# A language-model tower on eight cores: row-maximum matmuls on one row tile each, issued between the other row tile's score matmuls, and value products in pairs

### What is the reference?

```python
h = W_eff[x]                                        # (4, 1024, 512)
# attention on layernorm(h): 32 query heads, 8 key/value heads, head size 16
q, k, v = x @ Wq, x @ Wk, x @ Wv
attn = softmax(einsum('bhqd,bhkd->bhqk', q, repeat(k, 4)) * 16 ** -0.5)
out = einsum('bhqk,bhkd->bhqd', attn, repeat(v, 4)) @ Wo
h = h + out
h = h + ffn(layernorm(h))                           # 512 -> 2048 -> 512, ternary weights
```

### What does the change do?

A unit now reads only the 48 rows of its own row tile; `q6` loses the axis of the row tile, and the zero fills of `q6` and `k6` are gone. The two scores of a tick are those of two key tiles on one row tile, the one that the tick's unit does not use, and they are issued in turn with the two halves of the unit. The values are weighed for two key tiles in a row, at the end of every second tick, after that tick's units and scores. The outputs are copied and turned one tick earlier, and two early feed-forward stages are put at other ticks.

```diff
-PV_LAG = 3
-SLOTS = PV_LAG + 1
-OUTPUTS_AT = PV_LAG - 1
-TURN_AT = OUTPUTS_AT + 1
+PV_LAG = 2
+SLOTS = 2 * PV_LAG
+OUTPUTS_AT = PV_LAG
+TURN_AT = OUTPUTS_AT
 def unit_place(u):
-    x, c = u % ROW_TILES, u // ROW_TILES
+    x, c = (u + LEAD) % ROW_TILES, u // ROW_TILES
-def step_order(k):
-    return ((k + 1) % ROW_TILES, k % ROW_TILES)
+def tick_items(k):
+    return [(k // 2 * 2 + h, 1 - k % 2) for h in range(2)]
+def item_of(k, x):
+    return 2 * (k // 2 * 2 + 1 - x) + k % 2
...
-            for piece in unfilled[1]:
-                pool.memset(piece, 0.0).then_inc(S.zeroed_late, 1)
...
-            for piece in unfilled[0]:
-                act.activation(piece, zero[:].broadcast_to(piece.shape), ACT.Copy).then_inc(S.zeroed, 1)
...
                 if k < STEPS:
-                    for x in step_order(k):
-                        exponentials(k, x)
+                    for kt, x in tick_items(k):
+                        exponentials(kt, x)
...
-                last = pe.matmul(banks[:, S1_BANKS[n % 2] + half, :], q6[:, x, g * TILE_HEADS + j, first:first + P],
-                                 k6[:, g, half * BANK:(half + 1) * BANK], start=True, stop=True)
+                rows = slice(x * TILE_ROWS, x * TILE_ROWS + PART_ROWS)
+                last = pe.matmul(banks[:, S1_BANKS[n % 2] + half, :], q6[rows, g * TILE_HEADS + j, first:first + P],
+                                 k6[rows, g, half * BANK:(half + 1) * BANK], start=True, stop=True)
...
             def weigh(k):
-                pe.wait_ge(S.exp, 2 * (k + 1))
+                pe.wait_ge(S.exp, item_of(k, 0) + 1)
...
             for k in range(-LEAD, STEPS + DRAIN):
                 unit = k + LEAD if k + LEAD < len(unit_of) else None
-                weighed = k - PV_LAG if PV_LAG <= k < STEPS + PV_LAG else None
-                late = weighed is not None and weighed % TB == 0
-                if weighed is not None and not late:
-                    weigh(weighed)
-                if unit is not None:
-                    unit_half(unit, 0)
-                    unit_half(unit, 1)
-                if 0 <= k < STEPS:
-                    for x in step_order(k):
-                        scores(k, x)
-                if late:
-                    weigh(weighed)
+                first = k - PV_LAG - 1
+                weighed = (first, first + 1) if 0 <= first < STEPS and k % 2 == 1 else ()
+                items = tick_items(k) if 0 <= k < STEPS else [None, None]
+                for half in range(2):
+                    if unit is not None:
+                        unit_half(unit, half)
+                    if items[half] is not None:
+                        scores(*items[half])
+                for step in weighed:
+                    weigh(step)
...
 EARLY_SCALAR = {...
-                STEPS - 1: "copy_xq_t 1, silu 0"}
+                STEPS - 1: "copy_xq_t 1",
+                STEPS + 2: "silu 0"}
 EARLY_VECTOR = {...
-                STEPS + 3: "dequantise_u 0"}
+                STEPS + 2: "dequantise_u 0"}
```

More of the change, by code:

```diff
@@ L131, in score_uses @@
         if k < STEPS:
-            for x in step_order(k):
-                at[("item", k, x)] = len(uses)
-                uses.append(("item", 2 * k + step_order(k).index(x)))
+            for kt, x in tick_items(k):
+                at[("item", kt, x)] = len(uses)
+                uses.append(("item", item_of(kt, x)))
         s = outputs_at(k, TURN_AT)
@@ L159, in attention_semaphores @@
     S.one = sem("ones_set")
-    S.zero = sem("zero_set")
     S.ident = sem("identity_ready")
@@ L188, in attention_semaphores @@
     S.part_st = [sem(f"qk_parts_stored{i}") for i in range(2 + QM)]
-    S.zeroed = sem("first_operands_zeroed")
-    S.zeroed_late = sem("other_operands_zeroed")
     S.ones = sem("max_scale_set")
@@ L280, in core_programs @@
         ones = sb("ones", [P, P])
-        zero = sb("zero", [P, 1])
         h = [M.h[:, t, :] if t < OT else M.attn[:, t - OT, :] for t in range(TB)]
@@ L340, in quantised @@
             return (M.w1q, M.w2q)[w][:].rearrange("p c n -> p (c n)")[:, c * W_COLS:(c + 1) * W_COLS]
[L344 to L348, removed]
         tensor_stages, scalar_stages, vector_stages, pool_stages = ffn
@@ L400, in load_queries @@
                         heads = slice(m * GROUPS * TILE_HEADS, (m + 1) * GROUPS * TILE_HEADS)
-                        sp.dma_start(q6[row:row + HD, x, heads], src).then_inc(S.q_load[m], 16)
+                        sp.dma_start(q6[row:row + HD, heads], src).then_inc(S.q_load[m], 16)
             def place_max(s):
@@ L412, in place_max @@
                     src = A.max_dram[s % 2, x * n:(x + 1) * n].rearrange("(r j a) b i -> r j (a b i)", r=MAX_ROWS, a=HT)
-                    sp.dma_start(q6[row:row + MAX_ROWS, x, g * TILE_HEADS:(g + 1) * TILE_HEADS,
+                    sp.dma_start(q6[row:row + MAX_ROWS, g * TILE_HEADS:(g + 1) * TILE_HEADS,
                                     half * HQ:(half + 1) * HQ], src).then_inc(S.max_ld[s % 2], 16)
-            sp.wait_ge(S.zeroed, len(unfilled[0]))
             sp.wait_ge(S.ones, 1)
@@ L423, in _ @@
             store_parts(2)
-            sp.wait_ge(S.zeroed_late, len(unfilled[1]))
             load_other_keys()
@@ L544, in clamp @@
                 return dve.tensor_scalar(out, ids, 0.0, float(VOCAB - 1), ALU.max, ALU.min)
-            dve.memset(zero[:], 0.0).then_inc(S.zero, 1)
             dve.memset(ones[:], 1.0).then_inc(S.one, 1)
@@ L628, in _ @@
                 low_part(i)
-            dve.wait_ge(S.zeroed, len(unfilled[0]))
             dve.wait_ge(S.k_sel, 1)
@@ L704, in _ @@
         def _(act):
-            act.wait_ge(S.zero, 1)
-            for piece in unfilled[0]:
-                act.activation(piece, zero[:].broadcast_to(piece.shape), ACT.Copy).then_inc(S.zeroed, 1)
             upper = slice(N_TRAIN, P)
@@ L758, in _ @@
             high_part(2)
-            act.wait_ge(S.zeroed, len(unfilled[0]))
             act.wait_ge(S.k_sel, 1)
@@ L768, in exponentials @@
             def exponentials(k, x):
-                item = 2 * k + step_order(k).index(x)
+                item = item_of(k, x)
                 if k >= SLOTS:
@@ L969, in scores @@
                 pe.matmul(score_bank(use), k6[rows, g, kt * P:(kt + 1) * P],
-                          q6[rows, x, g * TILE_HEADS:(g + 1) * TILE_HEADS, half * HQ:(half + 1) * HQ],
+                          q6[rows, g * TILE_HEADS:(g + 1) * TILE_HEADS, half * HQ:(half + 1) * HQ],
                           start=True, stop=True).then_inc(S.s2, 1)
@@ L1527, in lm_tower @@
         M.k6 = sb("k6", [P, KV_HEADS, SEQ], F16)
-        M.q6 = sb("q6", [P, ROW_TILES, KV_HEADS * TILE_HEADS, OWN], F16)
-        M.fo = M.q6[:, 0].rearrange("p n t -> p (n t)").bitcast(F32)[:, 0:OT * D].rearrange("p (t n) -> p t n", t=OT)
+        M.q6 = sb("q6", [P, KV_HEADS * TILE_HEADS, OWN], F16)
+        M.fo = M.q6[:, 0:OT * 2].rearrange("p n t -> p (n t)").bitcast(F32).rearrange("p (t n) -> p t n", t=OT)
         M.start = sb("start", [P, SEQ + 2 * D], BF16)
-        late_junk = M.q6[:, 1].rearrange("p n t -> p (n t)").bitcast(BF16).rearrange("p (t n) -> p t n", t=OT)
-        M.junk = [sb("junk", [P, INNER], BF16), M.start[:, 0:INNER]] + [late_junk[:, t, :] for t in range(2, OT)]
+        late_junk = M.q6[:, OT * 2:].rearrange("p n t -> p (n t)").bitcast(BF16).rearrange("p (t n) -> p t n", t=OT // 2)
+        M.junk = [sb("junk", [P, INNER], BF16), M.start[:, 0:INNER]] + [late_junk[:, t, :] for t in range(OT // 2)]
         core_programs(nc, attention_semaphores(nc, ctx), F, M, A, feed_forward(nc, ctx, F, M))
```

### Where does the old version spend its time?

One profiled execution on the slowest core, in us unless ns is written; L12 is line 12 of the kernel. 1 busy time (PEld: TensorE's weight loads), 2 busy tenths in 40 slices (PEclk: granted clock), 3 DMA queues, 4 the chain that ended last, 5 costly groups with the idle time before them and its releaser, 6 DMA issues.

```text
span 387.4 us, 5812 instructions; the slowest of 8 cores (379.9 to 387.4 us)
## 1 busy us (share of the span) xinstructions
PE 327.6 (85%) x2116; PEld 131.0 (34%) x2123; DVE 278.6 (72%) x394; ACT 241.0 (62%) x427; POOL 120.8 (31%) x158
## 2 busy tenths in 40 slices
PE   4799779947999997899999999996697894668675
PEld 3297227411222221122222222222232442253543
DVE  4562477753788887788888888885467576879991
ACT  5455101534778885788797788875346894739442
POOL 6659100300000002313310000015534078918860
PEclk9989898985999999899999999998589996869889
DMA  5902782693000000312333113310000000000001
GB/s 96 286 28 69 133 106 71 149 305 93 2 1 3 4 0 4 110 56 64 104 109 105 50 69 111 109 29 4 0 1 0 2 0 2 0 0 12 16 29 54
DMA packets 13176, 23.09 MB, mean 60 GB/s; under 512 B 3708, under 2 KB 8028, under 8 KB 12764
## 3 DMA queue, kind: packets, MB, share of 16 engines
q0 software_dynamic: 3728, 14.94, 12.7%
q1 hardware_dynamic: 9420, 7.77, 9.2%
HBM read 19.89 MB, written 2.75 MB: 58 GB/s over the span
## 4 chain that ended last, share of the span: by engine, by line
PE 56%; DVE 14%; DMA 11%; issue 8%; POOL 6%; ACT 3%; SPq 1%; DVEq 0%; POOLq 0%; ACTq 0%
PE banks L945 15%; PE banks L983 14%; PE banks L969 11%; DMA max_dram<-max_turned 4%; PE banks L1209 3%; DMA k<-k_dram 3%; DMA h<-in_W,idx 2%; PE banks L874 2%; PE banks L1465 2%; PE banks L846 2%; PE banks L1473 2%; PE banks L1193 2%; DVE unit_max L640 2%; DVE f_ymx L1393 1%; DVE w2q L684 1%
## 5 line engine op out<-in xcount | busy, mean ns | idle before, releaser
L640 DVE TENSOR_REDUCE unit_max<-banks 128x1 f32<-128x1024 f32 x128 | 154.4, 1218 | 46.9 <-PE banks L945 46.7
L773 ACT ACTIVATE probs<-banks 128x512 f32<-128x512 f32 x256 | 134.7, 604 | 54.7 <-PE banks L969 54.4
L945 PE MATMUL banks<-k,q 128*128 128x512 f16 x256 | 80.3, 396 | 6.9 <-issue 2.9
L983 PE MATMUL banks<-probs,v 128*32 128x256 f32 x1024 | 83.4, 400 | 0.0
L969 PE MATMUL banks<-q,k 50*128 50x512 f16 x256 | 63.6, 396 | 18.6 <-DMA q<-max_dram 7.2
L969 PEld LDWEIGHTS banks<-q,k 50*128 50x128 f16 x256 | 16.4, 93 | 83.0 <-issue 37.1
L945 PEld LDWEIGHTS banks<-k,q 128*128 128x128 f16 x256 | 16.0, 98 | 59.6 <-issue 53.5
L983 PEld LDWEIGHTS banks<-probs,v 128*32 128x32 f32 x1024 | 20.7, 109 | 29.4 <-issue 21.8
L516 POOL TENSOR_SCALAR work<-work,w_scale 128x1024 f32<-128x1024 f32 x16 | 20.2, 1274 | 14.5 <-issue 14.4
L511 POOL PARTITION_ALL_REDUCE abs_tot<-abs_sum x2 | 0.8, 402 | 72.2 <-ACT junk L806 64.4
L1465 PE MATMUL banks<-ident,work 128*128 128x128 f32 x64 | 12.5, 377 | 7.3 <-DVE work L1401 7.3
(11 more groups left out here) (171 smaller groups left out, 429.0 us busy)
## 6 DMA issues: line engine op xcount, KB each, us to landing
work<-in_w1t POOLq DMA_DIRECT2D x8, 512.0 KB, 10.4
work<-in_w2t POOLq DMA_DIRECT2D x8, 512.0 KB, 3.7
q<-q_dram SPq DMA_DIRECT2D x24, 64.0 KB, 2.3
k<-k_dram SPq DMA_DIRECT2D x6, 224.0 KB, 7.5
work<-in_wq SPq DMA_DIRECT2D x1, 1024.0 KB
q_dram<-w2q SPq DMA_DIRECT2D x4, 256.0 KB, 2.7
wo_sb<-in_wo POOLq DMA_DIRECT2D x1, 1024.0 KB, 7.4
b_sb<-in_b POOLq DMA_DIRECT2D x1, 1024.0 KB, 6.4
```

Source lines behind the costliest of these rows:

```text
L640: dve.tensor_reduce(unit_max[:, s % 2, c:c + 1], banks[:, bank:bank + 2, :], AXY, ALU.max).then_inc(S.s1_read, 1)
L773: act.activation(probs[:, k % SLOTS, x], score_bank(use_at["item", k, x]), ACT.Exp).then_inc(S.exp, 1)
L945: last = pe.matmul(banks[:, S1_BANKS[n % 2] + half, :], q6[:, x, g * TILE_HEADS + j, first:first + P], k6[:, g, half * BANK:(half + 1) * B ...
L983: last = pe.matmul(banks[j * VW:(j + 1) * VW, PV_BANK, 0:HQ], v[:, kt, g, :], probs[:, k % SLOTS, x, jt, :], start=(kt == 0), stop=(kt == ...
```

### How long did it take before?

| | before |
|---|---|
| time, median of 3 runs | 391.24 us (389.71 to 393.09) |
| profiled execution: span of the slowest core | 387.4 us (cores 379.9 to 387.4) |
| TensorE matmul busy | 327.6 us, 85% |
| VectorE busy | 278.6 us, 72% |
| ScalarE busy | 241.0 us, 62% |
| GpSimd busy | 120.8 us, 31% |
| unit maxima on VectorE, L640 | 128 x 1218 ns |
| exponentials on ScalarE, L773 | 256 x 604 ns |
| TensorE share of the chain that ended last | 56% |

### Did it help?

Change in run time: +2.6%.

The changed kernel is slower: 400.31 us, the median of 4 runs (398.64 to 403.26), against 390.48 us for the kernel before beside it. The ratio is 1.0257, with a 95% interval of 1.0177 to 1.0337. The profiled execution has a span of 396.3 us on its slowest core.

A forecast was written before the change was run, and what follows sets the result against it. TensorE's order of work was taken to set attention's tick of 1.57 us, and VectorE to set it at 1.40 afterwards. 108 ticks x 0.17 = 18 us, so 391.2 - 18 = 373 us, 8 times in 10 between 364 and 387.

The forecast's parts named there:

- the stretch ahead of the first scores: Start of the kernel, before ticks have scores: only the removed zero fills were considered there, and put at nothing.
- the zero fills lie off the path: Ahead of the first keys: removing the zero fills was called probably off the path, worth nothing.
- What sets the tick: Attention's steady stage: TensorE's tick falls to 1.1 to 1.2 us, then VectorE sets 1.40 us instead of 1.57.
- its three banks: ScalarE's scores in attention: need of 1.31 us, only three score banks and weighing bursts, so tick 1.40 rather than 1.34.
- The size of the ticks' gain: Attention's ticks: 0.17 us gained in each of about 108 of 128 ticks, 18 us in all.
- The stalls of the weights' preparation: Preparing of feed-forward weights: chain stalls of 3.82 and 7.25 us last as long as before; faster ticks only wait more.
- The end: End of attention: reordered by a tick, which was put at nothing.
- The strongest case for slower: Attention's ticks: score waiting for its bank delays the maximum, weighing bursts add; tick 1.62 us, kernel 397 us; slower: chance 0.07.

### Why was the prediction wrong?

The prediction was 373 us, faster by 18, in a range from 364 to 387; the kernel took 400.3 us, slower by 9.8 than the one before.

**The main cause: TensorE ran at half clock ahead of the first scores.** The change puts every unit (the two matmuls for the row maxima of 128 queries) on the 48 rows of one row tile, the first 15 too, which have no scores beside them. In both kernels the granted clock fell just behind a wait for the queries' DMA. Before, it was back within 4 us; with the engine's other rows at rest in the units it stayed at about 0.50 (1.2 GHz) from 45 to about 86 us, though TensorE showed 15.00 us busy of 15. A unit and the float32 projection behind it then took 2.97 us instead of 1.29. The stretch from the first to the seventeenth maximum went from 28.4 to 47.2 us, a loss of 18.8 us. Putting the first 15 units of the kernel before on 48 rows, and nothing else, made it 408.7 us, 17.7 more than beside it; putting only those units of the changed kernel back on 128 rows (with the zero fills that this needs) made it 381.0 us; the zero fills alone left it at 397.8; and adding unread matmuls on the other row tile beside the first 14 of those units gave 381.9 us. In the Trainium skill, the page "TensorE: Matmul & The Clock Gate", section "Part 1: The HAM clock gate", has the clock follow how busy TensorE has been. The trace does not agree with that if busy is the profile's busy share, and the measurement decides: the engine was busy 25.00 of 25 us at a clock of 0.50. On the slowest cores, while units alternated with projections, the clock was up again where the units had rows at work on both tiles, by 128 rows or by a second matmul (0.81 to 1.00), and nowhere else (0.50 to 0.52).

**The step that failed: the stretch ahead of the first scores was put at nothing, and it cost 18.8 us.** The prediction added up a gain of 18 us over 108 ticks with scores. For everything ahead of them it said that the zero fills lie off the path and change nothing, and stopped there. On the fills nothing speaks against it (with them put back alone: 397.8 us, intervals of the ratios 1.0105 to 1.0206 and 1.0177 to 1.0337, which overlap). But the same diff line that frees a row tile for a score also empties it where there is no score, and the prediction never asked what the units ahead of the scores would do. The trace of before held a hint: on its slowest core the clock fell to 0.50 behind the wait for the queries (44 to 46 us) and was 1.00 again from 48 us, so this stretch was already one in which it had to recover.

**What sets the tick: the length right, the engine wrong.** It said that TensorE starved VectorE and ScalarE, that a unit half beside a score would bring the four matmuls of a tick from about 0.99 to 0.60 us, and that VectorE would then set a tick of 1.40 us instead of 1.57. Measured: 0.61 us for the four, and 24 undisturbed ticks in 34.2 us, 1.42 each, instead of 37.9 us, 1.58 each. But VectorE does not set them. Over these ticks ScalarE was busy 31.7 us and VectorE 31.0, and between 115 and 145 us the chain that ended last runs through ScalarE's exponentials (31%) and TensorE and not through VectorE; TensorE's weight loads for scores wait 9.6 us there for exponentials, which free the banks of the scores. The prediction had ScalarE close behind VectorE and added 0.06 us for its three banks, so that its 1.40 was near the measured 1.42 partly by that allowance and not by VectorE's need, which it put at up to 1.34 us. With the units on 128 rows in the new order the same ticks took 43.6 us, so the gain needs the shared array, and the order with the pairs does not give it by itself.

**The size of the ticks' gain: 13.8 us instead of 18.** 0.17 us for each of 108 ticks was forecast. Undisturbed ticks gave 0.15 to 0.17 (the last 39 went from 61.1 to 54.6 us). The 16 in which GpSimd rounds feed-forward weights did not gain 2.5 us but lost 2.8 (25.0 to 27.8). In the trace of after, VectorE's small operation on the maxima took 2.53 us instead of 0.17 twice in them, ending with GpSimd's rounding:

```profile
184.63 2.53 DVE L637 TENSOR_SCALAR max_parts<-unit_max 128x8 f16<-128x8 f32 x1
```

```profile
184.16 0.72 POOL L483 DMA_DIRECT2D work<-in_w2t  x1 [3.21 <-ACT w1q L782]
184.92 2.21 POOL L506 TENSOR_SCALAR work<-work,w_scale 128x1024 f32<-128x1024 f32 x2
```

The first is VectorE, the others GpSimd: the issue of a load and two roundings. The short operation starts while the load is being issued and ends with the second rounding, at about 187.1 us. In the Trainium skill, the page "SBUF — State Buffer", section "SBUF: two separate sides", has VectorE, in a mode that uses two ports, and GpSimd hold a shared pair of ports one at a time, each for a whole instruction. The trace agrees in that the short operation ends when the long ones do; it lasted over three instructions in a row and not one, and no row shows in which mode it ran. Over the span the 16 such operations of VectorE took 4.8 us before and 8.3 after. Part of the loss is again the clock: TensorE stood idle for 2.28 us, up to 189.01 us, behind such an operation, and its clock was 0.50 from 189 to 192 us. The two cores whose clock stayed at 1.00 in these 16 ticks took 26.3 us, the other six 27.1 to 28.3; before, cores at 1.00 took 24.7 to 25.3. No run here moved the rounding away, so that this makes up the lost gain was not tested.

**The stalls of the weights' preparation: right.** Two stalls, in which the chain shows an engine that waits for nothing visible, were forecast to stay as long as they were. They are 3.02 and 7.59 us, against 3.82 and 7.25.

**The end: no change forecast, 2.8 us lost.** The time from the last maximum to the end went from 123.3 to 126.1 us. Up to the second token tile's quantised operands, 38.8 us behind the last maximum in both kernels (median of the cores), nothing is lost. From these to the third tile's, in the feed-forward layer, it took 26.2 to 26.7 us before and 29.2 to 29.3 after, on every core. The change moved ScalarE's first silu from ahead of the last tick to behind it. The slowest core before (L1419 is silu, L1424 the gelu behind it):

```profile
299.95 0.69 ACT L1223 ACTIVATE xq_t<-banks,minus_round 128x512 bf16<-128x512 f32 x1 [0.49 <-PE banks L1201]
300.65 1.28 ACT L1419 ACT_TABLE_LOAD   x1
305.54 1.28 ACT L1424 ACT_TABLE_LOAD   x1
```

and after (L1401 and L1406):

```profile
306.41 0.69 ACT L1205 ACTIVATE xq_t<-banks,minus_round 128x512 bf16<-128x512 f32 x1 [0.69 <-PE banks L1183]
310.89 0.38 ACT L762 ACTIVATE o<-banks 128x256 f32<-128x256 f32 x1 [3.79 <-PE banks L967]
311.30 1.28 ACT L1401 ACT_TABLE_LOAD   x1
314.61 1.28 ACT L1406 ACT_TABLE_LOAD   x1
```

The gelu starts 5.6 us behind the second tile's operands before and 8.2 us behind them after, with 3.79 us of idle time of ScalarE ahead of the silu. This 2.6 us is the size of the loss; no run put the stage back, so that it is the cause is read from the traces and not tested.

**The strongest case for slower missed too.** It was that a score waiting for its bank between the halves of a unit would bring TensorE's tick to 1.62 us and the kernel to 397 us. The time came near and the reason did not: scores did wait for ScalarE, but the tick went down to 1.42 us, and the loss lay ahead of the ticks.

The parts: 18.8 lost ahead of the scores, 13.8 won in the ticks, 2.8 lost at the end and 0.5 won at the start make 7.3 us. Medians of stretches need not add up to that of the whole: the median spans of the cores, 382.7 and 391.4 us, lie 8.7 apart, and the times of the whole program, set by the slowest cores, 9.8.

### What carries over to other kernels?

When an operand is cut to fewer rows so that something else can run beside it, list every place where that matmul runs and ask what stands beside it there; where nothing does, look at the granted clock, since a busy share of 100% did not bring back the full clock here. Where such a stretch can't be filled with useful work, keep the full rows there, or give the idle row tile a matmul that nobody reads: here either was worth 17 to 19 us. And price a change stage by stage over the whole kernel, the short ones ahead of the loop included, before the loop's gain is multiplied by its ticks.

### What did the runs show of the hardware?

- The granted clock went with the rows at work, or with the work done in a given time, and not with the busy share. Units of 48 rows between 128-row float32 projections, TensorE busy 25.00 of 25 us: clock 0.50. The same stretch with 128-row units, or with a second 48-row matmul on the other row tile: 0.81 to 1.00.
- What kept the clock and what brought it back differed. One core that entered the stretch at full clock kept 1.00 with 48-row units for 12 us, and fell to 0.52 (60 to 72 us) only after its next wait, of 1.45 us. A core of another kernel did the same: 1.00 from 45 to 55 us, 0.50 from 60 to 70, with 2.5 us of idle time between.
- A unit half and a score on different row tiles start together (200.47 and 200.47 us), and the next pair starts 0.22 us later, so that two cost no more than one.
- A VectorE operation of 0.17 us took 2.53 us beside three GpSimd instructions in a row (184.16 to 187.13 us), and TensorE's wait of 2.28 us behind it was followed by 3 us at half clock.
- A changeover between 128-row matmuls and a row tile costs about 0.10 us for 512 columns at full clock: starts stand 0.32 us apart instead of 0.22. A unit and a projection with two changeovers take 1.59 us instead of 1.29. In the Trainium skill, "TensorEngine Tiling (Array Packing)", section "Key Properties", has a change of tiling mode drain the engine; these starts agree with that.
